# A cross-attention layer's scores moved onto 32x64 tiles of TensorE, with its softmax read straight from PSUM

### Which function is being tuned?

```python
h = jnp.concatenate([x, latents], axis=1)              # x: context, latents: stream
q = (latents @ q_w + q_b).reshape(b, k_len, NH, DH)
kv = (h @ kv_w + kv_b).reshape(b, p + k_len, NH, DH, 2)
kmat, v = (kv[..., 0], kv[..., 1])
attn = jnp.einsum('bkhd,bnhd->bhkn', q, kmat) / DH
full_mask = jnp.concatenate([attention_mask.astype(bool), jnp.ones((b, k_len), bool)], axis=-1)
attn = jnp.where(full_mask[:, None, None, :], attn, -jnp.inf)
attn = jax.nn.softmax(attn.astype(jnp.float32), axis=-1)
attn_out = jnp.einsum('bhkn,bnhd->bkhd', attn, v).reshape(b, k_len, H)
attn_out = attn_out @ out_w + out_b + residual
out = rmsnorm(attn_out, postnorm_w)
out = jax.nn.gelu(out @ mlp_w1 + mlp_b1) @ mlp_w2 + mlp_b2
return out + residual
```

### What was edited?

- **Scores.** A half is 8 heads of both batches of a tile (the former two units with the same `m`). Its scores are 8 products of 32 rows x 64 columns, each one pair of heads of one batch, 256 columns long: 4 row groups `r`, each into its own PSUM bank, x 2 batches, each into its own 64 partitions. The queries (`q2`) are no longer spread, and the keys (`kz`) have two copies in place of four.
- **Softmax.** VectorE takes the maximum of a half straight from the four banks, then subtracts it in two parts into `sc`; ScalarE makes the exponentials of a part in one instruction. One set of four banks holds the scores.
- **Mask.** No bias is added to the scores. Where a key is masked, VectorE overwrites it with the stream's key of the same place (`blend_keys`); GpSimd makes the flags (`blank_keys`) and ones that are zero for masked keys (`valid_ones`), and ScalarE multiplies the values with these as it copies them (`keep_values`, formerly on VectorE). The bias of the values goes through the output weights once, ahead of the first layer (`bias_of_values`), and GpSimd adds it to the residual (`add_biases`).
- **Order and banks.** The scores run two halves ahead, the transposes two units ahead of the values; `sc` and `pT` have 8 buffers in place of 4, and the accumulators share one bank. The banks of the MLP and the third layer are renumbered.

```diff
+        b_s2 = psum[:, 0:QUARTERS, 0:H]
+        b_p2T, b_kv2 = bank[4], bank[6]
+        b_o2, b_sum2 = bank[5][:, 0:H], bank[5][:, H:2 * H]
+        b_q2, b_x2 = bank[7][:, 0:H], bank[7][:, H:2 * H]
+        b_end2 = bank[7][:, 0:H]
...
+                def bias_of_values():
+                    pe.wait_ge(o0_kept[UNITS0 - 1], TRIPS)
+                    for k in range(KT):
+                        last = nc.tensor.matmul(b_d1[:, H:2 * H], l2_vb[:, k:k + 1].broadcast_to([P, P]), l2_ow[:, k, :],
+                                                start=(k == 0), stop=(k == KT - 1))
+                    last.then_inc(obv_made, 1)
...
-                def scores(i, k):
-                    u, b, m = k // UT, k // KT % BT, k % KT
+                def scores(i, h):
+                    u, m = h // KT, h % KT
                     pe.wait_ge(kz_made[u], KT * i + m + 1)
                     pe.wait_ge(q2_kept[u], i + 1)
-                    if k >= 2 or not is_first(i):
-                        pe.wait_ge(s2_kept[(k - 2) % UT], reached(i, k - 2))
-                    nc.tensor.matmul(b_s2[k % 2][:, :], qz[:, u, m, b, :, :], kz[:, u, m, :, b * L2_KEYS:(b + 1) * L2_KEYS],
-                                     start=True, stop=True).then_inc(s2_made[k % UT], 1)
+                    if h >= 1 or not is_first(i):
+                        pe.wait_ge(s2_less[(2 * h - 1) % UT], reached(i, 2 * h - 1))
+                    for r in range(QUARTERS):
+                        rows = slice(r * 2 * L2_D, (r + 1) * 2 * L2_D)
+                        for b in range(BT):
+                            last = nc.tensor.matmul(b_s2[b * S:(b + 1) * S, r, :], q2[rows, u, m, b, :],
+                                                    kz[rows, u, m, :, b * L2_KEYS:(b + 1) * L2_KEYS], start=True, stop=True)
+                    last.then_inc(s2_made[h], 1)
...
+                def values(i, h):
+                    u, m = h // KT, h % KT
...
+                    for w, acc in ((v2, b_o2), (None, b_sum2)):
+                        for b in range(BT):
+                            for p in range(2):
+                                for r in range(QUARTERS):
+                                    last = nc.tensor.matmul(
+                                        acc[r * 2 * L2_D:(r + 1) * 2 * L2_D, m * P + b * S:m * P + (b + 1) * S],
+                                        w[:, u, b, m * QUARTERS + r, 2 * p:2 * p + 2, :] if w is not None
+                                        else ones2[:, u, b, 2 * p:2 * p + 2, :],
+                                        pT[:, 2 * h + p, r, b * S:(b + 1) * S], start=(p == 0), stop=(p == 1))
...
                 def slot(i, k):
                     after = not is_last(i)
-                    if k + AHEAD < UNITS:
-                        scores(i, k + AHEAD)
+                    h = k // 2
+                    if k % 2 == 0 and h + 2 < HALVES:
+                        scores(i, h + 2)
+                    elif k % 2 == 0 and after:
+                        scores(i + 1, h + 2 - HALVES)
+                    if k % 2:
+                        values(i, h)
+                    if k + 2 < UNITS:
+                        turn(i, k + 2)
...
                 def exps(i, k):
-                    act.wait_ge(nmax2_made[k % UT], reached(i, k))
-                    for h in range(QUARTERS):
-                        last = nc.scalar.activation(sc[:, k % UT, h, :], sc[:, k % UT, h, :], ACT.Exp,
-                                                    bias=nmax[:, k % UT, h:h + 1])
-                    last.then_inc(p2_made[k % UT], 1)
+                    act.wait_ge(s2_less[k % UT], reached(i, k))
+                    nc.scalar.activation(sc[:, k, :, :], sc[:, k, :, :], ACT.Exp).then_inc(p2_made[k % UT], 1)
...
+                def blend_keys(i, u):
+                    dve.wait_ge(blank_made[u], i + 1)
+                    dve.wait_ge(k2_kept[u], i + 1)
+                    nc.vector.memset(scratch[:, :], 0.0)
+                    nc.vector.copy_predicated(keys2[:, u, :, :, 0, :],
+                                              spread(blank[:, u, :, :], 1, KT),
+                                              keys2[:, u, :, :, 1, :]).then_inc(k2_blended[u], 1)
+
+                def maxima(i, h):
+                    dve.wait_ge(s2_made[h], i + 1)
+                    nc.vector.reduce_max(nmax[:, h, :].rearrange("p (r o) -> p r o", o=2),
+                                         b_s2.rearrange("p r (o n) -> p r o n", o=2), AX.X, negate=True).then_inc(nmax2_made[h], 1)
+
+                def less_max(i, k):
+                    h, p = k // 2, k % 2
+                    if p == 0:
+                        dve.wait_ge(nmax2_made[h], i + 1)
                     if k >= UT or not is_first(i):
-                        dve.wait_ge(p2T_made[(k - UT) % UT], reached(i, k - UT))
+                        dve.wait_ge(p2T_made[k % UT], reached(i, k - UT))
+                    nc.vector.tensor_tensor(sc[:, k, :, :], b_s2[:, :, p * P:(p + 1) * P],
+                                            spread(nmax[:, h, p:KVH:2], 2, P), ALU.add).then_inc(s2_less[k % UT], 1)
...
+                def keep_values(i, u):
+                    act.wait_ge(v2_made[u], i + 1)
+                    act.wait_ge(ones2_made[u], i + 1)
+                    for b in range(BT):
+                        last = nc.scalar.mul(v2[:, u, b, :, 0:4:3, :],
+                                             b_kv2[:, b * H:(b + 1) * H].rearrange("p (h o d) -> p h o d", o=2, d=L2_D),
+                                             ones2[:, u, b, 0, 0:1])
+                    last.then_inc(v2_kept[u], 1)
...
+                def add_biases(i, u):
+                    n = SLOTS * i + u
+                    pool.wait_ge(x2tok_kept[u], i + 1)
+                    if not is_first(i):
+                        pool.wait_ge(res_made[u], i)
+                    nc.gpsimd.tensor_tensor(x_ob[:, u, :], x_tok[:, n, :], l2_obv[:, :], ALU.add).then_inc(x_ob_made[u], 1)
+                    nc.gpsimd.tensor_tensor(x_tok[:, n, :], x_tok[:, n, :], mlp_b2[:, :], ALU.add).then_inc(x2b_made, 1)
```

More of the change, by code:

```diff
@@ L74, in is_last, with is_early, is_late @@
     return isinstance(i, int) and i == TRIPS - 1
+def is_early(i):
+    return isinstance(i, int) and i <= 1
+def is_late(i):
+    return isinstance(i, int) and i >= TRIPS - 2
 def reached(i, k):
@@ L115, in sems @@
             return [sem(f"{name}{k}") for k in range(n)]
-        bank = [ctx.enter_context(nc.psum_tensor(f"bank{k}", [P, 512], F32)) for k in range(8)]
+        psum = ctx.enter_context(nc.psum_tensor("psum", [P, 8, 512], F32))
+        bank = [psum[:, k, :] for k in range(8)]
         ident = sb("ident", [P, P])
@@ L151, in build @@
             column(name) for name in ("l2_qb", "l2_kb", "l2_pw", "mlp_b1", "l3_bq", "l3_bk"))
-        l2_vb, l2_ob, mlp_b2, l3_bv, l3_bo, l3_gamma, l3_beta = (
-            row(name) for name in ("l2_vb", "l2_ob", "mlp_b2", "l3_bv", "l3_bo", "l3_gamma", "l3_beta"))
+        l2_vb = column("l2_vb")
+        l2_ob, mlp_b2, l3_bv, l3_bo, l3_gamma, l3_beta = (
+            row(name) for name in ("l2_ob", "mlp_b2", "l3_bv", "l3_bo", "l3_gamma", "l3_beta"))
         mlp_w1 = sb("mlp_w1", [P, KT, FF])
@@ L921, in build @@
         with_bo, stats3_made, centred, scaled = (sems(n, SLOTS) for n in ("with_bo", "stats3_made", "centred", "scaled"))
-        b_x3T, b_q3, b_p3T, b_end3 = (bank[k] for k in (0, 1, 5, 7))
-        b_s3 = (bank[3], bank[4])
-        b_o3 = (bank[6], bank[2])
+        b_x3T, b_q3, b_p3T, b_end3 = (bank[k] for k in (0, 1, 4, 7))
+        b_s3 = (bank[2], bank[3])
+        b_o3 = (bank[6], bank[5])
         UPS = 4
@@ L994, in trip @@
                         for u in range(SLOTS):
+                            blank_keys(i, u)
+                            valid_ones(i, u)
+                        for u in range(SLOTS):
                             for m in range(KT):
                                 mask_keys(i, u, m)
+                        add_biases(i, 0)
                     if not is_last(i):
-                        mask_keys(i + 1, 0, 0)
+                        for u in range(SLOTS):
+                            blank_keys(i + 1, u)
                     if not is_first(i):
@@ L1001, in trip @@
                     if not is_last(i):
+                        mask_keys(i + 1, 0, 0)
                         mask_keys(i + 1, 0, 1)
-                        mask_keys(i + 1, 1, 0)
+                        valid_ones(i + 1, 0)
+                    add_biases(i, 1)
                     rms_of(i, 0)
                     if not is_last(i):
+                        mask_keys(i + 1, 1, 0)
                         mask_keys(i + 1, 1, 1)
+                        valid_ones(i + 1, 1)
+                        add_biases(i + 1, 0)
                 each_trip(pool, trip)
                 rms_of(TRIPS - 1, 1)
[L1010 to L1014, removed]
                 for u in range(SLOTS):
@@ L1138, in values @@
```

(182 more changed lines are left out.)

189 lines of the change are left out of this document (90 added, 99 removed).

### What did one profiled run look like?

The page is one execution under the profiler, slowest core; times in us unless marked ns, Lnnn a source line. Parts: engine busy times, 40 slices in busy tenths (PEclk is TensorE's granted clock), DMA queues, the critical chain, the costliest instruction groups (busy, mean ns, idle before and its releaser), DMA issues.

```text
span 398.0 us, 9677 instructions
## 1 busy us (share of the span) xinstructions
PE 354.0 (89%) x3660; PEld 272.1 (68%) x3660; DVE 240.6 (60%) x501; ACT 201.6 (51%) x562; POOL 115.7 (29%) x144
## 2 busy tenths in 40 slices
PE   4899968999879999999998779999999998889862
PEld 3688858899756777777775568888866655555441
DVE  4288895365515565687678641000056899999965
ACT  2456533355526677677768642321556535454420
POOL 3010160000015214133332009000046666476411
PEclk9999997999969999999999999999999999999985
DMA  5911195032301111011000000000000000100000
GB/s 154 318 41 41 53 282 88 0 80 55 108 1 40 41 43 32 12 43 40 0 0 2 2 2 13 15 0 0 14 15 15 15 16 3 40 13 13 15 15 26
DMA packets 25760, 16.95 MB, mean 43 GB/s; under 512 B 16000, under 2 KB 24192, under 8 KB 25728
## 3 DMA queue, kind: packets, MB, share of 16 engines
q1 hardware_dynamic: 25728, 16.50, 14.4%
HBM read 9.16 MB, written 1.05 MB: 26 GB/s over the span
## 4 chain that ended last, share of the span: by engine, by line
PE 47%; DVE 16%; issue 5%; ACT 3%; POOL 1%; DVEq 0%; POOLq 0%; ACTq 0%
PE bank L1260 7%; PE bank L1245 7%; PE bank L1123 6%; PE bank L1090 4%; PE bank L1107 4%; DVE sc L1669 4%; PE bank L1150 4%; PE bank L1131 3%; DVE rsum L1679 3%; PE bank L1294 2%; PE bank L1161 2%; DVE res L1687 2%; PE bank L1099 2%; DVE nmax L1673 2%; DVE res L1699 2%
## 5 line engine op out<-in xcount | busy, mean ns | idle before, releaser
L982 POOL TENSOR_TENSOR kz<-keys,columns 128x1024 f32<-128x1024 f32 x16 | 30.2, 1896 | 103.0 <-ACT keys L1405 103.0
L1048 POOL TENSOR_TENSOR sc<-sc,nmax 128x512 f32<-128x512 f32 x32 | 33.8, 1057 | 71.1 <-DVE nmax L1673 71.1
L1428 ACT ACTIVATE sc<-sc,nmax 128x128 f32<-128x128 f32 x128 | 40.9, 395 | 8.0 <-DVE nmax L1600 7.9
L1527 ACT ACTIVATE sc<-sc 128x512 f32<-128x512 f32 x32 | 20.2, 630 | 43.5 <-POOL sc L1048 43.3
L1596 DVE TENSOR_TENSOR sc<-bank,key_bias 128x512 f32<-128x512 f32 x32 | 22.0, 687 | 31.5 <-PE bank L1123 31.5
L1304 PEld LDWEIGHTS bank<-ident,sc 128*128 128x128 f32 x128 | 14.1, 141 | 30.4 <-ACT sc L1527 26.4
L1294 PE MATMUL bank<-k3z,qz 128*128 128x512 f32 x64 | 33.4, 609 | 0.4
L1123 PE MATMUL bank<-kz,qz 128*128 128x512 f32 x64 | 32.8, 595 | 0.0
L1734 DVE TENSOR_TENSOR x_tok<-bank,x_tok 128x256 f32<-128x256 f32 (+1 forms) x8 | 3.4, 424 | 45.6 <-PE bank L1260 41.6
L1503 ACT ACTIVATE gT<-bank,columns 128x256 f32<-128x256 f32 x32 | 13.4, 469 | 32.9 <-PE bank L1245 32.9
L1245 PE MATMUL bank<-yT,mlp_w 128*128 128x256 f32 (+1 forms) x128 | 28.6, 379 | 0.0
(11 more groups left out here) (159 smaller groups left out, 790.2 us busy)
## 6 DMA issues: line engine op xcount, KB each, us to landing
mlp_w<-in_mlp_w SPq DMA_DIRECT2D x2, 1024.0 KB, 9.5
ring<-hT SPq DMA_DIRECT2D x8, 256.0 KB, 2.6
squares<-in_squares SPq DMA_DIRECT2D x1, 1536.0 KB, 10.8
x_ring<-in_x SPq DMA_DIRECT2D x8, 128.0 KB, 2.2
c_ring<-in_ctx SPq DMA_DIRECT2D x8, 128.0 KB, 2.2
l_weights<-in_l_weights SPq DMA_DIRECT2D x1, 1024.0 KB, 5.3
c_ring<-hT SPq DMA_DIRECT2D x8, 128.0 KB, 2.4
x_ring<-hT SPq DMA_DIRECT2D x8, 128.0 KB, 2.3
```

What stands on the lines that cost most here:

```text
L982: nc.gpsimd.tensor_tensor(kz[:, u, m, :, :], spread(keys2[:, u, m, :], 1, QUARTERS), spread(quarter_mask[:, :], 2, H), ALU.mult).then_inc( ...
L1048: nc.gpsimd.tensor_tensor(s, s, spread(nmax[:, k % UT, :], 2, S), ALU.add).then_inc(s3_less_max[k % UT], 1)
L1428: last = nc.scalar.activation(sc[:, k % UT, h, :], sc[:, k % UT, h, :], ACT.Exp, bias=nmax[:, k % UT, h:h + 1])
```

### What were the times without the change?

| what | us |
|---|---|
| median of 3 runs | 400.18 |
| lowest and highest of the 3 | 400.17, 400.49 |
| profiled execution, span from first to last instruction | 398.0 |
| TensorE (PE) busy, share of the span | 354.0, 89% |
| VectorE (DVE) busy | 240.6, 60% |
| ScalarE (ACT) busy | 201.6, 51% |
| GpSimd (POOL) busy | 115.7, 29% |

### Did it help?

The kernel now needs 2.6% less time.

The changed kernel took 389.43 us (median of 4 runs, 389.21 to 391.01) against 400.18 us; the ratio is 0.9735, with a 95% interval from 0.9705 to 0.9766. That is 10.75 us less.

What follows compares the result with a forecast made beforehand. TensorE was taken to set the pace in the second layer (about 113 to 233 us). From 400.2 us, 17 off for scores and 3 added (2 waits with fill, 1 bias product) gave 386 us, range 377 to 395.

Steps and rivals of the forecast that it cites:

- Size of the scores: Second layer, TensorE: each half's scores on tiles take 0.65 us, 16 x 0.65 = 10.4 against 27.5 us, a gain of 17.
- the overlap that it read in the values: Kernel before: 32 value records on 64x32 tiles take 0.61 us where 1.72 was the price, so 2.8 run at once.
- four at once (0.86): Scores of two units, 16 records: 0.86 us if four tiles run at once, against 3.4 one after the other.
- eight at once (0.43): Scores of two units, 16 records: 0.43 us if eight tiles run at once, against 3.4 one after the other.
- The other side: Scores: 32-row tiles don't run at once, scores take 55 us, kernel ends at about 427 us; slower given 0.10.
- The waits: Second layer: scores' single set of four banks makes halves wait 2.8 us on VectorE, mostly hidden; 2 us with the fill.
- The bias product at the head: Head of the first layer: the bias product adds 1 us.
- The exponentials off the path: ScalarE: four exponentials of 0.396 us a unit become one instruction, which is off the path.
- Counts kept: TensorE, second layer: transposes and values keep their counts.

### Why was the prediction right, and what it missed?

**The main cause** of the measured 10.75 us: the scores on 32x64 tiles of the array take TensorE 0.62 us a half (8 heads of both batches of a tile of tokens) in place of 1.72, 16 times, 17.6 us in all. About 12 us were given back, because in five of the eight tiles of tokens TensorE then waited 2.0 us for a copy that ScalarE had queued behind later work; smaller terms, below, make up the rest. Gain and loss were both shown by runs. With the scores put back onto the whole array the changed kernel took 409.0 us, slower than the kernel before at 400.2 to 401.1; with that one copy moved to the head of its slot it took 377.4.

**Size of the scores: right, but not worked out.** The prediction took 0.65 us a half, a gain of 17 us. Measured were 0.62 us, and 13.8 to 19.6 us between kernels with and without tiles. Its reason was the overlap that it read in the values, 2.8 products at once; by that a half would have taken 3.4 / 2.8 = 1.2 us and the gain would have been about 8 us. The 0.65 is a choice between its four at once (0.86) and eight at once (0.43), and was in part luck. It also took the values for products on tiles of 64 rows x 32 columns. The trace names them 128*32, of which four fill the array. So 2.8 was 0.7 of all there are, and 0.7 of eight tiles would give 0.61 us; but no row of the kernel before showed that tiles of different rows run at once. They do: one after the other the 16 records of a half (rows of the trace, two for each product) would take 3.4 us, so 5.5 ran at once on the average, of eight tiles, where the two groups of columns alone allow two. In the trace eight records start within 0.05 us, and the next eight 0.27 us after the first. The Trainium skill, "TensorEngine Tiling (Array Packing)", section Tiling Modes, says that tiles operate independently and lists eight of this form; the trace agrees in kind, at 5.5 of 8.

**The other side, 427 us if 32-row tiles did not overlap: did not happen**, by the same 0.62 us.

**The waits: the step that failed.** The prediction gave 2 us to new waits, fill included, and looked for them at the single set of banks, between VectorE's maximum and the next scores. It was right that little shows there: 0.7 us. It did not go through the lists of TensorE and ScalarE side by side. The output projection writes into the half bank that holds the transposes of the normalised rows, so it can't start until ScalarE has copied these out. The kernel before had the same rule, with a whole slot of work in between; the change left 1.3 us of TensorE's work there, a half's scores and four transposes of exponentials. And ScalarE's list has the copy, in slots 0 and 4 of the eight of a trip, behind the copy of those four transposes, which TensorE has only just issued (0.59 us), and behind the copy of the values (0.84 us), which the change moved from VectorE to this very place. So TensorE waits 2.0 us in five of the eight tiles of tokens, 10.1 us in all, and 1.6 us more went at a granted clock of 0.56 in the last tile. Putting the copy ahead of the values alone gave 4.4 us, putting it ahead of everything 12.0. That the forecast of 386 still came within 3.4 us of 389.4 is partly luck, two misses that offset: without these waits the kernel took 377.4, 8.6 us below the forecast, so the prediction also left some gains out.

**The bias product at the head, 1 us: not seen.** The second layer's first product starts at 112.45 us; in the kernel before it started at 112.81.

**The exponentials off the path: right.** 1.58 us a unit became 0.645, and ScalarE's busy time in three stretches of 20 us fell from 14 to 15 us to 11; TensorE waited for ScalarE all the same, because of order and not of load.

**Counts kept, but not prices.** The values fell from 1.22 to 1.03 us a half, 16 x 0.19 = 3.0 us, in an order that goes round four column groups in place of two. Transposes that follow a product on tiles take 0.59 us, those behind a whole-array product 0.44; now nearly all 32 pay this, some 4.8 us. In return the projections of keys, queries and values no longer follow one, and fell from about 1.9, 1.09 and 1.92 us to 1.73, 0.89 and 1.73, some 8 x 0.55 = 4.4 us over eight tiles. The Trainium skill's section just named says that a change of tiling mode drains TensorE; the 0.15 us agree: with the scores put back onto the whole array, the transposes behind them returned to 0.44, while those behind the values stayed at 0.59. These small terms are read from the traces, and only the transposes' was tested. Together, in us: -17.6 (scores) - 3.0 (values) + 4.8 (transposes) - 4.4 (projections) + 11.7 (waits and clock) = -8.5; 2.2 of the 10.75 stay unexplained, 0.4 of them ahead of the second layer and 1.2 behind it, where from the MLP's first product to the end 164.6 us became 163.4.

### What carries over to other kernels?

When a change shortens the engine that sets the pace, go through the lists of the engines that feed it, slot by slot: a copy that it needs next, for its data or only for the bank that the copy empties, must not stand behind one that waits for what it has just issued. A copy moved onto another engine costs most by what it is put in front of. And a small product over few rows was worth putting on tiles of the array, here with each row group in its own bank (no other layout was run), but count the steps that follow each change of tiling.

### What did the runs show of the hardware?

- Of eight 32x64 tiles of the array, each row group writing its own bank, 5.5 ran at once on the average in 32-bit floats: 16 records of 256 columns in 0.62 us, where one record takes 0.215.
- The first whole-array work behind tiles costs 0.15 us more: four transposes 0.59 us against 0.44.
- The granted clock can fall behind short waits, and need not. With whole-array scores, the output projection behind one wait of 2.0 us took 1.93 us, at a granted clock of 0.54, and behind the other four 1.10 to 1.20. In the last tile of the changed kernel it took 1.89 us, at a clock of 0.56, mostly the lower level of 1.2 GHz. With the copy moved, the clock stayed at 1.00 there and it took 1.13, though the same two stalls of 1.2 and 1.3 us stand right before it in both kernels; what was gone was the wait of 2.0 us 9 us earlier. With that wait shortened to 1.3 us the clock fell all the same, to 0.56.
